# Four blocks of cross-attention and feed-forward on one core: loads of the prologue on one queue, unused matmuls at the start, and 128-row expansions in the second expert layer

## What was changed

Context comes in eight pieces of 256 KB, each with a semaphore of its own, then x in four pieces, all on SyncE's queue. A row of `dots` is set to zero first and four matmuls on it precede the first projection; their result is overwritten. VectorE's order of value evictions and statistics is another. In the second expert layer GpSimd sets rows 64 to 127 of `gT` to zero, the expansion matrix is padded with 64 rows of zeros, and the expansions run over all 128 rows.

```diff
+            for t in range(T):
+                sp.dma_start(ctxn[:, t, :], a["ctx"][t * P:(t + 1) * P, :]).then_inc(sem(f"ctx_in{t}"), 16)
             for h in range(T // 2):
-                sp.dma_start(ctxn[:, 2 * h:2 * h + 2, :], a["ctx"][...]).then_inc(sem(f"ctx_in{h}"), 16)
+                sp.dma_start(X[:, 2 * h:2 * h + 2, :], a["x"][...]).then_inc(sem(f"x_in{h}"), 16)
...
-            sp.dma_start(Bf[0:F1.er, :], a["f1_b"]).then_inc(sem("ff_in"), 16)
+            sp.dma_start(Bf[:, :], a["f1_b"]).then_inc(sem("ff_in"), 16)
...
+                pe.wait_ge(sem("zeros"), 1)
+                for k in range(4):
+                    pe.matmul(ps["y"][:, :], dots[:, 0, 0:P], dots[:, 0, :], start=True, stop=True)
                 pe.wait_ge(sem("w0_in"), 16)
                 for m in range(2 * T):
...
-                    if m % 4 == 0:
-                        pe.wait_ge(sem(f"ctx_in{t // 2}"), 16)
+                    if m % 2 == 0:
+                        pe.wait_ge(sem(f"ctx_in{t}"), 16)
...
-                    pe.matmul(ps[("oT", "y", "q", "kv")[t % 4]][:, :], gT[0:f.er, t, :], Bf[0:f.er, :],
+                    if t == 0 and f.er < P:
+                        pe.wait_ge(sem("gT_rest"), 1)
+                    pe.matmul(ps[("oT", "y", "q", "kv")[t % 4]][:, :], gT[:, t, :], Bf[:, :],
                               start=True, stop=True).then_inc(sem("ff_mm"), 1)
...
-            for h in range(T // 2):
-                act.dma_start(X[:, 2 * h:2 * h + 2, :], a["x"][...]).then_inc(sem(f"x_in{h}"), 16)
...
             attention(L1, F1, 2)
+            pool.wait_ge(sem("x_add"), L1.end)
+            pool.wait_ge(sem("ln_shift"), 8)
+            pool.memset(gT[F1.er:P, :, :], 0.0).then_inc(sem("gT_rest"), 1)
+            pool.wait_ge(sem("gT_rest"), 1)
...
+                dve.memset(dots[:, 0, :], 0.0).then_inc(sem("zeros"), 1)
...
-                for t in range(T):
-                    if t < 4:
-                        v_out(t)
-                    dve.wait_ge(sem(f"x_in{t // 2}"), 16)
-                    stats(t)
-                    if t == 3:
-                        mean_var(0, 0)
-                    elif t == 5:
-                        v_out(4)
-                        v_out(5)
-                        norm_x(0)
-                        norm_x(1)
-                    elif t == 7:
-                        mean_var(0, 1)
-                        v_out(6)
-                        v_out(7)
+                for t in range(3):
+                    v_out(t)
+                stats_in(0)
+                v_out(3)
+                stats_in(1)
+                mean_var(0, 0)
+                v_out(4)
+                stats_in(2)
+                v_out(5)
+                stats_in(3)
+                mean_var(0, 1)
+                norm_x(0)
+                norm_x(1)
+                v_out(6)
+                v_out(7)
```

More of the change, by code:

```diff
@@ L284, in _ @@
             sp.dma_start(b0[:, :], a["b0"]).then_inc(sem("b0_in"), 16)
+            for t in range(T):
+                sp.dma_start(ctxn[:, t, :], a["ctx"][t * P:(t + 1) * P, :]).then_inc(sem(f"ctx_in{t}"), 16)
             for h in range(T // 2):
-                sp.dma_start(ctxn[:, 2 * h:2 * h + 2, :], a["ctx"][2 * h * P:2 * (h + 1) * P, :].rearrange("(t p) d -> p t d", p=P))\
-                    .then_inc(sem(f"ctx_in{h}"), 16)
+                sp.dma_start(X[:, 2 * h:2 * h + 2, :], a["x"][2 * h * P:2 * (h + 1) * P, :].rearrange("(t p) d -> p t d", p=P))\
+                    .then_inc(sem(f"x_in{h}"), 16)
             sp.dma_start(E0[:, :, :], a["head_sum"]).then_inc(sem("e_in"), 16)
@@ L764, in _ @@
             act.sem_inc(sem("dots_ev"), 2)
-            for h in range(T // 2):
-                act.dma_start(X[:, 2 * h:2 * h + 2, :], a["x"][2 * h * P:2 * (h + 1) * P, :].rearrange("(t p) d -> p t d", p=P))\
-                    .then_inc(sem(f"x_in{h}"), 16)
             def copy(out, in_):
@@ L1291, in norm_x, with stats_in @@
                                       ALU.subtract, ALU.mult).then_inc(sem("ln_xn"), 1)
-                for t in range(T):
-                    if t < 4:
-                        v_out(t)
-                    dve.wait_ge(sem(f"x_in{t // 2}"), 16)
-                    stats(t)
-                    if t == 3:
-                        mean_var(0, 0)
-                    elif t == 5:
-                        v_out(4)
-                        v_out(5)
-                        norm_x(0)
-                        norm_x(1)
-                    elif t == 7:
-                        mean_var(0, 1)
-                        v_out(6)
-                        v_out(7)
+                def stats_in(h):
+                    dve.wait_ge(sem(f"x_in{h}"), 16)
+                    stats(2 * h)
+                    stats(2 * h + 1)
+                for t in range(3):
[13 more added lines that the diff above has]
+                v_out(7)
                 for t in range(2, T):
@@ L1811 @@
         "f1_ar": rows(np.concatenate([ranks(v["L1_ffn_A"]), v["L1_ffn_Wr"]], 0)),
-        "f1_b": np.ascontiguousarray(v["L1_ffn_B"].transpose(0, 2, 1).reshape(64, D)),
+        "f1_b": np.concatenate([v["L1_ffn_B"].transpose(0, 2, 1).reshape(64, D), np.zeros((64, D), f32)], 0),
         "f2_ar": rows(np.concatenate([v["L2_ffn_W_base"], ranks(v["L2_ffn_lora_A"].transpose(0, 2, 1)),
```

## The program it belongs to

```python
x = x + _L0_xattn_ref(_layernorm(x), ctx, ...)
x = x + _L0_ffn_ref(_layernorm(x), ...)      # 8 experts of rank 16
x = x + _L1_xattn_ref(_layernorm(x), ctx, ...)
x = x + _L1_ffn_ref(_layernorm(x), ...)
...
# _L0_xattn_ref: 1x1 projections over the 64 channels
q = Wq @ x + bq;  k = Wk @ cond + bk;  v = Wv @ cond + bv
...
# _L1_ffn_ref: 4 experts, rank 16
gates = softmax(top 2 of x @ Wr.T)
mid = jnp.einsum('tf,erf->ter', flat, A)
all_deltas = jnp.einsum('ter,eor->teo', mid, B)
delta = jnp.sum(gates[:, :, None] * all_deltas, axis=1)
```

## The kernel as it stood

| | before |
|---|---|
| time, median of 3 runs | 2038.93 us (2034.05 to 2039.77) |
| profiled execution, own time | 2037.74 us |
| its span | 2035.9 us |
| TensorE matmul busy | 1965.3 us (97%) |
| VectorE busy | 1441.9 us (71%) |
| ScalarE busy | 780.0 us (38%) |
| GpSimd busy | 590.6 us (29%) |
| chain that ended last, by engine | PE 84%, DVE 6%, POOL 4%, issue 3% |

### Profiler output for the unedited kernel

How to read it: one execution, slowest core, us unless ns; L and a number is a source line. 1 busy time by engine, 2 the same in 40 slices (tenths; PEclk the granted TensorE clock), 3 DMA queues, 4 the chain that set the end, 5 groups by cost and what they waited for, 6 DMA issues and landing times.

```text
span 2035.9 us, 31344 instructions
## 1 busy us (share of the span) xinstructions
PE 1965.3 (97%) x11694; PEld 1656.5 (81%) x11694; DVE 1441.9 (71%) x2823; ACT 780.0 (38%) x1583; POOL 590.6 (29%) x388
## 2 busy tenths in 40 slices
PE   7797899999999999999999999899999999999999
PEld 2133799999868888888888887799989899999987
DVE  6998577777856767667676676576767666676785
ACT  2241533433443344444444442443333334333332
POOL 4895411110032232232232214231222223122212
PEclk9999999999979999999999999999999999999999
DMA  4102100100020010111011001010100101010001
GB/s 143 43 0 47 52 28 19 34 28 3 2 70 27 30 50 27 35 45 31 30 45 37 21 8 57 24 38 23 37 27 27 37 24 37 24 37 27 27 1 42
DMA packets 29637, 68.36 MB, mean 34 GB/s; under 512 B 6128, under 2 KB 7280, under 8 KB 29488
## 3 DMA queue, kind: packets, MB, share of 16 engines
q1 hardware_dynamic: 28016, 63.74, 10.4%
q10 hardware_dynamic: 1472, 2.62, 0.4%
HBM read 59.99 MB, written 2.10 MB: 30 GB/s over the span
## 4 chain that ended last, share of the span: by engine, by line
PE 84%; DVE 6%; POOL 4%; issue 3%; ACT 1%; DMA 1%; SPq 0%; DVEq 0%; POOLq 0%; ACTq 0%
PE ps_y L368 7%; PE ps_y L370 7%; PE ps_y L369 7%; PE ps_q L368 7%; PE ps_q L369 7%; PE ps_q L370 7%; PE ps_s L636 6%; PE ps_kv L370 6%; PE ps_kv L369 6%; PE ps_kv L368 6%; PE ps_qT L621 3%; POOL pv_prod L1195 3%; PE ps_oT L368 2%; PE ps_oT L370 2%; PE ps_oT L369 2%
## 5 line engine op out<-in xcount | busy, mean ns | idle before, releaser
L1137 POOL TENSOR_TENSOR rnorm<-meansq,mhalf 128x5 f32<-128x5 f32 (+1 forms) x128 | 159.2, 1244 | 961.8 <-DVE meansq L1535 961.8
L1531 DVE TENSOR_REDUCE sumsq<-squares 128x5 f32<-128x640 f32 (+1 forms) x128 | 113.5, 887 | 287.2 <-ACT squares L936 287.2
L368 PE MATMUL ps_kv<-wqkv_hi,hT_hi 128*128 128x256 f32 (+1 forms) x1024 | 287.5, 281 | 1.5 <-DVE qk_hat L1550 1.5
L370 PE MATMUL ps_kv<-wqkv_hi,hT_lo 128*128 128x256 f32 (+1 forms) x1024 | 287.6, 281 | 0.0
L770 ACT ACTIVATE oT_hi<-ps_oT 128x512 fp32r<-128x512 f32 (+2 forms) x256 | 117.8, 460 | 442.5 <-PE ps_oT L370 441.4
L369 PE MATMUL ps_kv<-wqkv_lo,hT_hi 128*128 128x256 f32 (+1 forms) x1024 | 287.2, 280 | 0.0
L368 PE MATMUL ps_y<-wo_hi,oT_hi 128*128 128x512 f32 x608 | 253.4, 417 | 3.3 <-DVE oT_lo L1259 3.2
L368 PE MATMUL ps_q<-wqkv_hi,hT_hi 128*128 128x512 f32 (+1 forms) x640 | 247.0, 386 | 0.0
L370 PE MATMUL ps_q<-wqkv_hi,hT_lo 128*128 128x512 f32 (+1 forms) x640 | 245.7, 384 | 0.0
L369 PE MATMUL ps_q<-wqkv_lo,hT_hi 128*128 128x512 f32 (+1 forms) x640 | 245.5, 384 | 0.0
L370 PE MATMUL ps_y<-wo_hi,oT_lo 128*128 128x512 f32 x608 | 240.5, 396 | 0.0
(11 more groups left out here) (313 smaller groups left out, 4151.2 us busy)
## 6 DMA issues: line engine op xcount, KB each, us to landing
stage<-in_l_qkv SPq DMA_DIRECT2D x64, 384.0 KB, 3.1
stage<-in_l_o SPq DMA_DIRECT2D x36, 512.0 KB, 3.8
stage<-in_l_qkv SPq DMA_DIRECT2D x16, 288.0 KB, 2.9
v_by_head<-v_padded SPq DMA_DIRECT2D x32, 66.0 KB, 2.3
x<-in_x ACTq DMA_DIRECT2D x4, 512.0 KB, 8.5
ctxn<-in_ctx SPq DMA_DIRECT2D x4, 512.0 KB, 10.3
ctxT<-in_ctxT SPq DMA_DIRECT2D x1, 2048.0 KB, 8.1
out_x<-x SPq DMA_DIRECT2D x8, 256.0 KB, 2.0
```

Source lines behind the costliest of these rows:

```text
L368: pe.matmul(out, sh, mh, start=(k == 0), stop=False)
L370: last = pe.matmul(out, sl, mh, start=False, stop=(k == n - 1))
L1137: pool.tensor_tensor(rs[:, 0:k], ms[:, 0:k], mhalf[:, 0:k], ALU.pow).then_inc(sem("rnorm"), 1)
L1531: dve.tensor_reduce(ss[:, 0:nq], sq[:, 0:nq * d].rearrange("p (h c) -> p h c", h=nq), AX.X, ALU.add)\
```

## Timing with the edit

The edit hardly moved the run time (-0.42%).

The kernel after takes 2028.04 us (median; 2027.38 to 2029.97), the kernel before 2038.93 us in the same comparison (2034.05 to 2039.77). The ratio is 0.9958, 95% interval 0.9945 to 0.9971: 0.42% or about 8.6 us faster, clear of noise; the two medians lie 10.9 us apart. The profiled execution after took 2028.04 us with a span of 2026.2 us, 9.7 us under the span before.

The account below looks back on a forecast made before the run. TensorE, busy for 97% of the span, was taken as the bound, with time coming back only where its matmuls run slowly or wait on a chain: 2038.9 - 5.5 (second expert layer) - 0.8 (prologue) = 2032.6 us, range 2028.0 to 2037.5.

Parts of the forecast that it names:

- the larger term: Second expert layer: expansions over 128 rows bring the clock back early; 4.5 to 7 us off the chain, likeliest 5.5.
- Clock falls all the same, returns early: Second expert layer: clock still falls at 577 us, returns within about 3.5 to 5 us, during the first four expansions.
- VectorE's work then set the pace: Second expert layer: once the last four expansions and unused matmuls run faster, VectorE's updates become the limit.
- The prologue: Start of kernel: zero matmuls move the slow stretch ahead of the data, up to 2.6 us on TensorE; 0.8 us counted.
- VectorE would end the stage: Prologue: VectorE's eight value evictions, statistics and normalisations in one order end the stage, so only 0.8 us is counted.
- The way to the other side: Expert layer stays at 1.2 GHz despite zero rows; zero matmuls hold TensorE until about 9.7 us: 2040 us.

## Looking back

### Why the prediction was right, and where its terms were off

The prediction said 2032.6 us (2028.0 to 2037.5) and faster with 0.52; 2028.04 us lies inside that range by 0.04 us. The five runs spread from 2027.38 to 2029.97 us, so that the median fell inside and not just outside is luck. The forecast gain was 6.3 us; measured were 8.6 us by the ratio and 10.9 us between the medians. The mechanism of the larger term was right; in this pair of traces both terms came out larger than forecast.

**The main cause** is the second expert layer: in the two traces in which the clock had dropped to 1.2 GHz there, it stayed there through all eight 64-row expansions although TensorE was busy but for a gap of 0.68 us; in the three traces with 128 rows, half of them zeros, it was back at 2.4 GHz after about 3.5 us. From the first expansion to the next attention the trace before took 23.96 us and the trace after 17.09 us, 6.9 of the 9.7 us of span that were gained. Undoing only the row count in the kernel after took it to 2036.77 us, with the clock at 0.50 from about 572 to 599 us; the row count alone (with its memset and padding) took the kernel before from 2037.36 to 2030.6 us. By the ratios to the kernel before, the 128 rows are worth 4.7 us with the old prologue and 6.7 us on top of the new one, each uncertain by 2 us or more. Zeros in the added rows are enough.

**Clock falls all the same, returns early: right.** After the change it fell at 574.6 us and was back at 578.0 us, during the third expansion. The forecast laid the fall to the work ahead of the expansions, not to the expansions. That fits the traces as far as they go: in one it fell near 572 us, before the first expansion, and behind twelve unused 128-row matmuls eight 64-row expansions ran at full clock. But with the new expansions in the old kernel the same work came before them, and it fell only at 582.8 us, so what brings it down stays open.

With the clock up, VectorE's work then set the pace, as forecast. Before, the chain that ended last went through all eight expansions and the unused matmuls behind them; after, it leaves TensorE behind the second expansion and goes on through VectorE, then GpSimd and ScalarE (start, length, engine, output):

```profile
578.01 0.69 DVE x L1482
578.70 1.23 DVE z L1446
...
582.79 1.79 DVE ln_stats L1270 x3
...
585.57 1.04 POOL ln_rstd L1130
586.92 0.82 ACT xn L804
```

**The size of that term: 5.5 us forecast, 6.9 us measured.** The sum counted 3.6 us for the last four expansions (half of 7.2 us) and 1.4 us for the unused matmuls behind them, 5.0 us; the further 0.5 us has no row. The priced parts came out near that: the last four took 3.7 instead of 7.2 us, 3.5 us less, and the stretch from their end to the next attention 5.4 instead of 6.6 us, 1.2 us less. What was missing are 2.2 us that the text did not price: from the first to the fifth expansion 10.17 us became 7.96 us. Of these, 1.7 us are the third and fourth expansions, which already ran with the clock up, and 0.5 us the three unused matmuls, the four transposes and the waits between the halves, where TensorE now stood 0.59 us for VectorE's gating.

**The prologue: 0.8 us forecast, 1.9 us in this pair of traces, and the reason for it was wrong.** The prediction credited the zero matmuls with moving the stretch at 1.2 GHz ahead of the data. They did move it, but they outlasted the wait for the data. Without them the kernel took 2027.87 us, no more than with them (2028.04 us), and the first attention's products started 0.9 us earlier (28.48 against 29.36 us): the first 256 KB piece of context was there at 5.23 us in that trace, while in the other the zero matmuls kept TensorE until 8.88 us. That VectorE would end the stage was right: in both traces it sets the pace from its third value eviction until about 24 us, and that eviction started at 14.23 us with the zero matmuls and at 13.35 us without.

What is left as the source of the prologue's gain is the load in smaller pieces ahead of x, and VectorE's new order; no run separated the two. The share is also less certain than the pair suggests. With the old prologue the products started at 31.29, 29.73 and 30.12 us in three traces, as the first projection, which waits for the first 512 KB piece, started at 8.67, 6.84 or 7.11 us. With the new one they started at 29.36 us and, in the trace with 64-row expansions, at 29.69 us, hardly before the earliest of the old. By the ratios, the new prologue is worth about 1.8 us with 64-row expansions (0.9991, 0.9981 to 1.0001, so not clear of noise) and 3.9 us with 128-row ones, again uncertain by 2 us or more.

**The way to the other side did not come about.** It had zero rows count for nothing with the clock; the clock came back under them. In the prologue the four zero matmuls took from 2.73 to 8.88 us, less than four times 1.71 us, and the projections behind them came every 0.86 us from the first one on.

### What to carry to other kernels

Where a profile shows TensorE busy and the granted clock at 0.50, look at how many rows the matmuls there contract over. Here, padding 64 rows with zeros to 128 cost a 0.95 us memset on GpSimd, off the chain, and no matmul time, and gave 6.9 us of span in one pair of traces. Rows alone were not enough, though: with the 64 rows put back, the 128-row passes of 68 columns ahead of the expansions also stayed at 0.50 for some 6 us with TensorE busy. Before you put unused matmuls at the start, see when the data are there: in this kernel they ended at 8.88 us, and in the trace without them the data were there at 5.23 us.

### What the runs showed of the hardware

- Busy time as a profile counts it did not bring TensorE's clock back here. Two stretches of the kernel before, in which 64-row fp32 matmuls ran back to back, as the windows show them:

```profile
578.00:582.00 4.00, 4.00 (x6) 1.62 (x5) 2.69 (x7) 1.55 (x3) 3.10 (x2) 0.50 0.04 13
...
590.00:594.00 4.00, 4.00 (x6) 1.31 (x4) 2.56 (x5) 1.02 (x2) 1.77 (x1) 0.50 0.27 73
```

  TensorE is busy for 4.00 of 4.00 us in both, at 0.50. The Trainium skill, "TensorE: Matmul & The Clock Gate", section "What's actually happening", says that the clock is set by how busy TensorE has been recently; these rows show a TensorE that the profile counts as busy and that stays at the lower level. With 128-row expansions of the same columns it was back at the higher level after about 3.5 us in three traces.
- A 64-row pass of 512 columns costs what a 128-row pass costs: one expansion every 0.86 us at full clock, 1.71 us at half, for either row count. The same page, in the table under "Why this matters for your kernels", says so for a single matmul of 32 rows; the trace agrees for 64.
- The clock column can be wrong at the start. Windows of the kernel before:

```profile
9.00:14.00 5.00, 5.00 (x7) 1.90 (x7) 1.35 (x2) 1.97 (x2) 0.00 (x0) 1.00 1.05 386
```

  The column says 1.00, while the projections come every 1.71 us, the pace of 1.2 GHz. There the pace of the matmuls has to be read, not the column.
- The kernel's time spreads more with 64-row expansions: 2031.9 to 2041.08 us in 22 runs of the kernel before, and 2029.73 to 2038.94 us in ten runs of the kernel after with the 64 rows put back, against 2027.38 to 2029.97 us in five runs of the kernel after. The mean granted clock of these runs was 0.987 to 0.992, 0.986 to 0.993 and 0.990 to 0.994. Where the clock falls differs from trace to trace (572 and 577.2 us with 64 rows; 573.8, 574.6 and 582.8 us with 128; not at all in this layer behind twelve unused matmuls), which fits the spread but does not prove it.
